# Moving a decay product from VectorE to ScalarE, and applying expert weights at the scatter instead of at the end

## The chip, the cores and the metric

The kernel runs on one core of a Trainium2 chip. The metric is the device time of one execution in microseconds. Several engines work side by side, each on its own list of instructions, in order: PE (TensorE, matmul), DVE (VectorE), ACT (ScalarE), POOL (GpSimd) and SP (SyncE, here only issuing DMAs). They wait for each other through semaphores. An instruction that waits holds up everything behind it on its own engine.

## The reference, cut to what matters

The input is 8 sequences of 512 positions with 128 features. There are two layers, each with a normalisation, a mixer and a feed-forward part:

- Layer 0: a gated recurrence (three 128x128 projections, logs and exponentials, a scan over time) and an fp8-rounded 128x128 product.
- Layer 1, mixer: a bidirectional state-space model with 4 heads of 64 channels in chunks of 128 positions. For each direction and chunk, `states = B^T (x * dt * decay)`, where `decay` has one value for each position and head. The output is gated with `silu(z)`, divided by its root mean square over 256 channels (a sum of squares for each position), and projected.
- Layer 1, feed-forward: a mixture of 8 experts, of which each position takes the best 2 by its logits. With the two logits l1 >= l2 the weights are `w1 = 1/(1 + exp(l2 - l1))` and `w2 = 1 - w1`. The result is `x + mixer + w1 * expert_1(xn) + w2 * expert_2(xn)`.

## The kernel before, in words

There are three stages.

**Rounds** (`round_(n)`, n = 0 to 8, one function of that name on each of PE, DVE, ACT and POOL). Round n works on several sequences at once: layer 0 of one sequence (`l0_*`), convolution and routing of the next (`conv`, argument c = n + 1), the eight chunk steps ("units" u = 0 to 7, both directions in turn) of sequence n, and gate, norm and projection of sequence n - 1 (`gate`). The order on each engine is written out by hand in its `round_`. For a unit u:

- DVE multiplies inputs with decays (`mx_decayed`, L987: `xdd <- xdt * ea`, one tensor_tensor of 128x256). It does this one unit ahead.
- PE makes the new state from `xdd` (`mx_unit`, L583) and the segment sums (`mx_segments`, L546).
- ACT takes their exponential (`mx_decay`, L1548), and DVE masks it (`mx_decay`, L1008: `mm_`). PE multiplies with it (`mx_within`, L563) and shifts the carried part in (`mx_shift`, L591).
- POOL scales the old state (`mx_carried`, L1779: `stt_`), and DVE adds it (`mx_state`, L1030).

Also in a round: DVE picks the two experts of each position (`route_picks`, L1213 to L1223, 14 small instructions, each waiting for the one before), PE ranks them, and DVE makes the slot numbers and two columns of the scattered rows (`route_slots`, L1229 to L1235). POOL scatters the rows (`scatter`, L1848, 4 DMAs between each two carried states). DVE scales layer 0's numbers for fp8 (`l0_quantise`, L873 to L880, tile `magic`), and POOL rounds them (`l0_round`, L1731: `xqr`), which it must do before its `mx_carried` of the round. ACT squares the gated output (`mx_squares`, L1552), PE sums both halves of 128 channels with eight one-column matmuls between those of a convolution (`mx_squares`, L607), and DVE, POOL and PE go on to the norm and `mx_project` (L620). DVE adds neighbours' terms (`mx_neighbours`, L1035) and the skip term (`mx_skip`, L1000), on which PE's next convolutions (`mx_conv`, L480) wait.

Round 7 also lays out the experts' tiles (`plan_*`). There DVE subtracts the two best logits of all sequences (L1241), ACT takes the exponential (L1611) and DVE makes the weights at the end of the round (`pick_weights`, L1288 to L1290).

**Experts** (`experts`, 72 tiles of 128 rows in slots). For each tile: an SP load of `xe`, PE transpose, first product (L781), ACT silu, DVE product (L1296), PE transpose and second product (L790, L798), a DVE copy to `ye` (`ex_result`, L1310), and a POOL scatter of the unweighted rows to `pairs` (L1861). `ex_rows` (L1303) gives the target rows.

**Sums** (`combine`). SP loads the two rows of each position of all eight sequences (512 KB each, L381). For six sequences DVE adds `weight * row` with eight scalar_tensor_tensor of 128x128 each (L1338); for sequences 3 and 7 POOL does it with two products (L1749) and two sums (L1754) of 128x512. SP stores each sequence (L326), in order.

## Time and profile before

| | |
|---|---|
| median of 3 runs | 670.48 us (670.33 to 670.82) |
| the profiled execution itself | 668.53 us |
| its span, from first to last instruction | 666.1 us |
| mean granted TensorE clock | 0.923 of full speed |
| prologue and round 0 | to about 99 us |
| rounds 1 to 8 | 99 to 512 us, 54.3 us each for rounds 2 to 5 |
| experts | 512 to 632 us |
| sums | 632 to 666.1 us |

The profiled execution's time is its span and 2.4 us around it. Busy shares of the whole span mix these stages, so each stage has to be read by itself. In a timeline, `[2.87 <-ACT ...]` behind an instruction says that its engine sat idle for 2.87 us before it and whose signal ended that. The difference of two start times on one engine is what an instruction really costs its queue; the printed durations of neighbours overlap a little.

### The profile page before, as it was taken

The page shows a single profiled execution, that of the slowest core. Times are in us where ns is not written, and L with a number is a line of the kernel's source. Part 1 is how long each engine was busy: PE and PEld are TensorE (multiplying, and loading weights), DVE is VectorE, ACT ScalarE, POOL GpSimd, SP SyncE. Part 2 cuts the span into 40 slices and gives each one's busy share as a digit, 9 for nine tenths or more (in the row PEclk, how much of TensorE's full clock was granted, in tenths as well). Part 3 has the DMA queues.
Part 4 walks back from the last instruction along what each step waited for, and adds up shares of the span by engine and source line. Part 5 has one row for each costly group of instructions (what it writes and reads, how often), then busy time and mean ns, then how long its engine had stood idle before and what let it go on. Part 6 is the DMA issues. An engine that isn't in the chain of part 4 may idle for free.

```text
span 666.1 us, 11484 instructions
## 1 busy us (share of the span) xinstructions
PE 549.2 (82%) x3050; PEld 391.8 (59%) x3066; DVE 479.0 (72%) x1237; ACT 347.5 (52%) x679; POOL 336.8 (51%) x427
## 2 busy tenths in 40 slices
PE   3048778989989999998998998997888999999900
PEld 1034664766767666676676776775666666666600
DVE  3756658797997997898799799858862444444447
ACT  3628557375566566756747556524313545544500
POOL 5634823830870772383195077074411767667733
PEclk9659779899999999999999999999897999999955
DMA  6400000000000010000000005000200222222165
GB/s 207 87 0 1 32 0 1 28 6 1 10 26 1 0 34 1 1 28 5 2 18 18 0 5 194 27 26 16 58 1 17 79 77 75 74 75 79 41 209 169
DMA packets 33646, 28.83 MB, mean 43 GB/s; under 512 B 7856, under 2 KB 30770, under 8 KB 33345
## 3 DMA queue, kind: packets, MB, share of 16 engines
q1 hardware_dynamic: 28992, 19.20, 10.1%
q0 software_dynamic: 4608, 9.07, 4.1%
q8 instruction: 22, 0.36, 0.2%
q14 instruction: 24, 0.19, 0.1%
HBM read 17.03 MB, written 11.75 MB: 43 GB/s over the span
## 4 chain that ended last, share of the span: by engine, by line
PE 40%; DVE 23%; POOL 17%; issue 12%; ACT 5%; DMA 1%; DVEq 0%; POOLq 0%; ACTq 0%; SPq 0%
PE bank L781 9%; PE bank L480 7%; POOL slots L1848 7%; PE bank L798 5%; DVE front L978 4%; DVE x_all L1338 3%; PE bank L790 2%; POOL nb L1772 2%; POOL stt_ L1779 2%; PE bank L409 2%; DVE st L854 2%; PE bank L513 2%; POOL rstd L1725 2%; DVE mm_ L1008 1%; PE bank L769 1%
## 5 line engine op out<-in xcount | busy, mean ns | idle before, releaser
L480 PE MATMUL bank<-uT_hi,wc 128*128 128x512 f32 x256 | 88.2, 450 | 7.6 <-DVE w_in L1000 4.4
L1861 POOL DMA_INDIRECT pairs<-zs,to_row x72 | 71.6, 994 | 29.0 <-issue 27.2
L1848 POOL DMA_INDIRECT slots<-xr,slot x64 | 70.2, 1097 | 17.4 <-issue 17.4
L1296 DVE TENSOR_TENSOR xqr<-magic,bank 128x256 f32<-128x256 f32 x72 | 30.3, 421 | 61.9 <-ACT magic L1655 60.9
L781 PE MATMUL bank<-work,xnT 128*128 x144 | 73.8, 594 | 0.0
L1722 POOL TENSOR_TENSOR vpe<-mv,eps 128x4 f32<-128x4 f32 x16 | 4.0, 249 | 132.1 <-DVE mv L860 132.0
L480 PEld LDWEIGHTS bank<-uT_hi,wc 128*128 128x128 f32 x256 | 49.7, 200 | 19.1 <-DVE w_in L1000 5.0
L1008 DVE SCALAR_TENSOR_TENSOR mm_<-bank,gm 128x512 f32<-128x512 f32 x64 | 43.8, 684 | 20.3 <-ACT bank L1548 20.1
L1548 ACT ACTIVATE bank<-bank 128x512 f32<-128x512 f32 x64 | 37.6, 587 | 37.6 <-PE bank L546 37.5
L1655 ACT ACTIVATE magic<-bank 128x256 f32<-128x256 f32 x72 | 27.7, 384 | 56.5 <-PE bank L781 56.5
L798 PE MATMUL bank<-work,xqs 128*128 x288 | 44.7, 278 | 0.1
L978 DVE SCALAR_TENSOR_TENSOR front<-praw,tapc,front 128x511 f32<-128x511 f32 (+2 forms) x48 | 43.0, 908 | 1.1
L563 PE MATMUL bank<-mm_,xdt 128*64 128x128 f32 (+1 forms) x512 | 42.9, 289 | 0.0
L563 PEld LDWEIGHTS bank<-mm_,xdt 128*64 128x64 f32 x512 | 27.2, 138 | 21.1 <-issue 20.7
L1506 ACT ACTIVATE front<-bank,cb 128x512 f32<-128x512 f32 x16 | 11.0, 689 | 54.5 <-PE bank L480 54.5
L798 PEld LDWEIGHTS bank<-work,xqs 128*128 128x128 f32 x288 | 37.8, 191 | 1.2 <-issue 0.4
L480 PE MATMUL bank<-uT_lo,wc 128*128 128x512 f32 x128 | 36.9, 411 | 0.0
L578 PE MATMUL bank<-state,front 128*128 128x256 f32 x96 | 31.1, 406 | 6.6 <-DVE yo L1018 3.1
L546 PE MATMUL bank<-right,left 128*128 128x512 f32 x64 | 36.3, 567 | 0.0
L591 PE MATMUL bank<-cst,yo 128*128 128x128 f32 (+1 forms) x192 | 33.7, 300 | 0.0
L1779 POOL TENSOR_TENSOR stt_<-state,ea 128x256 f32<-128x256 f32 x32 | 23.4, 731 | 19.3 <-DVE state L1026 14.7
L583 PE MATMUL bank<-xdd,btm 128*128 128x256 f32 x96 | 29.2, 386 | 1.9 <-issue 1.9
(244 smaller groups left out, 1463.5 us busy)
## 6 DMA issues: line engine op xcount, KB each, us to landing
xe<-slots SPq DMA_DIRECT2D x72, 66.0 KB, 1.8
x_all<-in_x SPq DMA_DIRECT2D x8, 256.0 KB, 5.5
work<-in_w SPq DMA_DIRECT2D x1, 2048.0 KB, 7.8
wc<-pairs SPq DMA_DIRECT2D x4, 512.0 KB, 5.5
out<-x_all SPq DMA_DIRECT2D x8, 256.0 KB, 2.6
pairs<-zs,to_row POOLq DMA_INDIRECT x72, 2.5
slots<-xr,slot POOLq DMA_INDIRECT x64, 2.4
work<-in_w SPq DMA_DIRECT2D x1, 1024.0 KB, 9.9
```

Of the source, the lines that this page charges most:

```text
L480: mm = nc.tensor.matmul(ps[:], one, u[:, first + k:first + k + S], start=(part == 0 and k == 0), stop=(part == 2 and k == len(w) - 1))
L546: nc.tensor.matmul(seg_ps[:], left[n % 2][:, u, :], right[n % 2][:].rearrange("p h l -> p (h l)"), start=True, stop=True).then_inc(seg_mm, 1)
L563: mm = nc.tensor.matmul(y_ps[ct][row:row + HDIM, first:last], xdt[n % 2][:, d, c, h * HDIM:(h + 1) * HDIM], mm_[:, u % 2, h, first - lo:la ...
L591: mm = nc.tensor.matmul(y_ps[ct][:, first:last], yo[:, u % 2, ct * P:(ct + 1) * P], cst[:, IDENT, first - lo:last - lo], start=False, stop ...
L781: nc.tensor.matmul(bank[2 + n % 2][:], xeT[:, n % 2, :], ws1[:, bass.ds(e, 1), :].rearrange("p a f -> p (a f)"), start=True, stop=True).th ...
L798: mm = nc.tensor.matmul(bank[6 + n % 2][:, 0:D], hidT[:, n % 2, f * P:(f + 1) * P], ws2[:, bass.ds(e, 1), f, :].rearrange("p a d -> p (a d)"),
L978: v.scalar_tensor_tensor(rows[:, k:S], praw[:, q, 0:S - k], tapc[:, q, TAPS - 1 - k:TAPS - k], rows[:, k:S], ALU.mult, ALU.add).then_inc(t ...
L1008: v.scalar_tensor_tensor(mm_[:, u % 2, :, :], seg_ps[:].rearrange("p (h l) -> p h l", h=HEADS), 1.0, gm[:, d, c, :].unsqueeze(1).to_broadc ...
L1548: act(seg_ps[:], seg_ps[:], ACT.Exp).then_inc(dec_r, 1)
L1779: g.tensor_tensor(stt_[:, d, :].rearrange("p (h q) -> p h q", h=HEADS), state[:, d, :].rearrange("p (h q) -> p h q", h=HEADS), ea[n % 2][: ...
L1848: g.indirect_dma_start(slots_d, bass.IndirectOffsetOnAxis(ap=slot[:, k, j:j + 1], axis=0), xr[:, j, :], None).then_inc(scattered, 16)
L1861: g.indirect_dma_start(pairs_d, bass.IndirectOffsetOnAxis(ap=to_row[:, n, :], axis=0), ye[:, n, :], None, bounds_check=B * S * TOP - 1, oo ...
```

## The change

1. The product `xdd <- xdt * ea` goes from DVE to ACT. It becomes four activations of 128x64, one for each head, with the decay as the per-partition scale. ACT does units 0 and 1 at the end of the round before, and units 2 to 5 right behind `mx_decay` of units 1 to 4.
2. The weights are made in every round (`route_exp` on ACT, `route_weights` on DVE, ahead of `l0_quantise`). The first weight travels in a column of the scattered rows. The experts' results are multiplied at the copy out of PSUM with (second choice or not, 1 or 0) - w1, so with -w1 for a first choice and with w2 for a second. The sums at the end are then one subtraction and one addition of 128x512 for each sequence, all on DVE; POOL has none.
3. On DVE `route_picks` comes before `mx_decay(n, 1)`; the two columns of the rows are filled there too.
4. POOL adds the two halves of the squares (one tensor_tensor of 128x512), and PE sums with four matmuls instead of eight, which start four convolution matmuls later (`LATE`).

```diff
+LATE = 4
-PICKED, RANKED, ROUTED = 14, 16, 20
+GAPPED, PICKED, WEIGHED, RANKED, ROUTED = 15, 17, 19, 21, 23
...
 # PE, mx_squares(n, q)
-                    pe.wait_ge(sq_r, 2 * n + 2)
+                    pe.wait_ge(sq_sum, n + 1)
...
-                if q < NT * CT:
-                    j, ct = q // CT, q % CT
-                    mm = nc.tensor.matmul(l0a_ps[:, j:j + 1], skip[n % 2][:, ct, j * P:(j + 1) * P], cst[:, ONES, 0:1],
-                                          start=(ct == 0), stop=(ct == CT - 1))
+                if q < NT:
+                    mm = nc.tensor.matmul(l0a_ps[:, q:q + 1], skip[n % 2][:, 0, q * P:(q + 1) * P], cst[:, ONES, 0:1],
+                                          start=True, stop=True)
...
-                    mx_conv(c, 1, (lambda q: mx_squares(n - 1, q)) if gate else None)
+                    mx_conv(c, 1, (lambda q: mx_squares(n - 1, q - LATE)) if gate else None)
...
 # DVE, round_
                 if units:
                     mx_state(n, 0)
-                    ahead(1)
+                if conv:
+                    route_picks(c)
+                if units:
                     mx_decay(n, 1)
-                if conv:
-                    route_picks(c)
...
                 if gate:
                     mx_mean(n - 1)
+                if conv:
+                    route_weights(c)
                 if l0:
                     l0_quantise(l)
...
                 if conv:
-                    mx_decayed(c, 0)
                     mx_decay(c, 0)
-                if n == B - 1:
-                    pick_weights()
...
 # DVE, end of route_picks, then route_weights
+                then(route, at, v.tensor_tensor(gap[:], best[:, 1, :], best[:, 0, :], ALU.subtract))
+                if b > 1:
+                    v.wait_ge(scattered, 16 * NT * TOP * (b - 1))
+                then(route, at, v.tensor_scalar(xr[:, :, D], xr[:, :, D], float(TOP * S), None, ALU.add))
+                then(route, at, v.tensor_copy(xr[:, :, D + 1], low[:, 0, :]))
+
+            def route_weights(b):
+                at = [ROUTED * (b - 1) + PICKED]
+                v.wait_ge(gap_exp, b)
+                then(route, at, v.tensor_scalar(denom[:], gap[:], 1.0, None, ALU.add))
+                then(route, at, v.reciprocal(xr[:, :, D + 2], denom[:]))
...
 # DVE, ex_rows and ex_result
+                v.scalar_tensor_tensor(signed[:, n, :], xe[:, n, D + 1:D + 2], tile_rev[:, bass.ds(i, 1)],
+                                       xe[:, n, D + 2:D + 3], ALU.not_equal, ALU.subtract).then_inc(row_r, 1)
...
-                v.tensor_copy(ye[:, n, :], bank[6 + n % 2][:, 0:D]).then_inc(ye_r, 1)
+                v.wait_ge(row_r, i + 1)
+                v.tensor_scalar(ye[:, n, :], bank[6 + n % 2][:, 0:D], signed[:, n, :], None, ALU.mult).then_inc(ye_r, 1)
...
 # DVE, combine
+                for b in range(B):
                     v.wait_ge(pair_in[b], 16)
+                    rows = x_all[:, b * NT:(b + 1) * NT, :]
+                    v.tensor_tensor(rows, rows, pair[b][:, :, 0, :], ALU.subtract).then_inc(sum1, 1)
+                    v.wait_ge(sum1, b + 1)
+                    v.tensor_tensor(rows, rows, pair[b][:, :, 1, :], ALU.add).then_inc(sum2, 1)
...
 # ACT
+            def route_exp(b):
+                s.wait_ge(route, ROUTED * (b - 1) + GAPPED)
+                act(gap[:], gap[:], ACT.Exp).then_inc(gap_exp, 1)
+
+            def mx_decayed(n, u):
+                d, c, _ = unit(u)
+                s.wait_ge(xdt_r, 4 * n + 4)
+                s.wait_ge(ea_r, n + 1)
+                s.wait_ge(st_mm, 6 * n + u - 1)
+                for h in range(HEADS):
+                    own = slice(h * HDIM, (h + 1) * HDIM)
+                    one = act(xdd[:, u % 2, own], xdt[n % 2][:, d, c, own], ACT.Copy, scale=ea[n % 2][:, 4 + d, c, h:h + 1])
+                one.then_inc(xdd_r, 1)
...
 # ACT, round_
                     mx_decay(n, 1)
+                    mx_decayed(n, 2)
...
                     exponentials()
                 if units:
                     mx_decay(n, 2)
+                    mx_decayed(n, 3)
+                if conv:
+                    route_exp(c)
                 if l0:
                     l0_exp1(l)
...
                     mx_decay(c, 0)
+                    mx_decayed(c, 0)
+                    mx_decayed(c, 1)
...
 # POOL, first in round_ and in last
+            def mx_squares(n):
+                g.wait_ge(sq_r, 2 * n + 2)
+                g.tensor_tensor(skip[n % 2][:, 0, :], skip[n % 2][:, 0, :], skip[n % 2][:, 1, :], ALU.add).then_inc(sq_sum, 1)
```

## Rows read from the trace of the kernel before

**Rows 1.** Busy by stretch: length, PE, PEld, DVE, ACT, POOL us (instructions), PE clock, DMA share, GB/s.
```profile
207.70:262.00 54.30, 50.48 (x302) 36.88 (x303) 48.35 (x117) 34.45 (x56) 27.71 (x30) 1.00 0.03 11
...
512.00:632.00 120.00, 117.87 (x633) 77.68 (x633) 55.08 (x213) 60.50 (x211) 82.31 (x138) 1.00 0.26 71
...
644.00:648.00 4.00, 0.00 (x0) 0.00 (x0) 3.96 (x12) 0.00 (x0) 1.59 (x2) 0.50 1.09 348
...
117.10:120.70 3.60, 3.59 (x9) 2.81 (x10) 3.60 (x6) 0.00 (x0) 3.60 (x4) 0.50 0.00 0
```

**Rows 2.** Timeline of DVE in round 3: start us, us, line, operation [idle before].
```profile
212.81 0.69 DVE L1008 SCALAR_TENSOR_TENSOR mm_<-bank,gm 128x512 f32<-128x512 f32 x1 [2.87 <-ACT bank L1548]
...
216.56 1.42 DVE L1035 SCALAR_TENSOR_TENSOR skip<-nb,dcol,skip 128x512 f32<-128x512 f32 x2
...
220.78 0.68 DVE L1008 SCALAR_TENSOR_TENSOR mm_<-bank,gm 128x512 f32<-128x512 f32 x1
...
225.33 1.12 DVE L1235 COPY xr<-low 128x4 f32<-128x4 f32 x1
...
246.31 0.42 DVE L1030 TENSOR_TENSOR state<-stt_,bank 128x256 f32<-128x256 f32 x1 [0.49 <-POOL stt_ L1779]
```

**Rows 3.** Timeline of POOL in round 3.
```profile
223.80 1.27 POOL L1731 TENSOR_TENSOR xqr<-xqs,magic 128x512 f32<-128x512 f32 x1 [0.94 <-DVE magic L880]
...
245.54 0.63 POOL L1779 TENSOR_TENSOR stt_<-state,ea 128x256 f32<-128x256 f32 x1
```

**Rows 4.** Timeline of ACT in round 3.
```profile
218.06 0.69 ACT L1504 ACTIVATE xs<-bank,cb 128x512 f32<-128x512 f32 x1 [1.87 <-PE bank L480]
...
220.06 0.58 ACT L1548 ACTIVATE bank<-bank 128x512 f32<-128x512 f32 x1
...
242.89 0.37 ACT L1537 ACTIVATE prefix_hi<-bank,cst 128x128 fp32r<-128x128 f32 x1
```

**Rows 5.** Groups of instructions: busy us, mean ns of one | idle us before.
```profile
L987 DVE TENSOR_TENSOR xdd<-xdt,ea 128x256 f32<-128x256 f32 x48 | 24.6, 512 | 0.0
...
L1425 ACT ACTIVATE xn<-x_all,offset,rstd 128x128 f32<-128x128 f32 x32 | 13.1, 480 | 7.2 <-POOL offset L1727 7.2
...
L1661 ACT ACTIVATE xnT<-bank 128x128 f32<-128x128 f32 x72 | 19.7, 273 | 10.1 <-PE bank L769 9.6
...
L900 DVE TENSOR_TENSOR scans<-scans,work 128x512 f32<-128x512 f32 x8 | 5.5, 692 | 0.3
```

**Rows 6.** Timeline of DVE in round 0.
```profile
58.53 0.48 DVE L873 TENSOR_SCALAR xqs<-xq,inv_hi 128x512 f32<-128x512 bf16 x1
...
63.70 1.41 DVE L1000 SCALAR_TENSOR_TENSOR skip<-bank,dcol,xs 128x512 f32<-128x512 f32 x2
```

**Rows 7.** Timeline of ACT in round 0.
```profile
59.62 1.28 ACT L1555 ACT_TABLE_LOAD   x1
```

**Rows 8.** Timelines of PE, rounds 1 and 3.
```profile
117.11 3.78 PE L480 MATMUL bank<-uT_hi,wc 128*128 128x512 f32 x8 [3.20 <-DVE w_in L1000]
...
227.30 2.11 PE L480 MATMUL bank<-uT_hi,wc 128*128 128x512 f32 x8 [0.60 <-DVE w_in L1000]
```

**Rows 9.** Timelines of PE and DVE where rounds 7 and 8 end.
```profile
477.99 1.95 PE L607 MATMUL bank<-cst,skip 128*128 128x1 f32 x16 [1.09 <-ACT skip L1552]
...
501.10 3.21 PE L607 MATMUL bank<-cst,w_in 128*128 128x1 f32 x16 [3.31 <-ACT w_in L1552]
...
475.16 0.17 DVE L1288 TENSOR_SCALAR denom<-weight 128x32 f32<-128x32 f32 x1
...
475.98 1.29 DVE L1052 TENSOR_TENSOR yg<-skip,zs 128x512 f32<-128x512 f32 x2
```

**Rows 10.** The sums: timelines of DVE and POOL, and the stores (KB each, us to landing).
```profile
641.79 16.22 DVE L1338 SCALAR_TENSOR_TENSOR x_all<-wc,weight,x_all 128x128 f32<-128x128 f32 x32 [8.04 <-DMA wc<-pairs]
...
652.31 2.08 POOL L1749 TENSOR_TENSOR front<-front,weight 128x512 f32<-128x512 f32 x2 [1.09 <-DMA front<-pairs]
...
out<-x_all SPq DMA_DIRECT2D x8, 256.0 KB, 2.6
```

More of the change, by code:

```diff
@@ L223, in build @@
         slot = sb("slot", [P, TOP, NT], U32)
-        best = sb("best", [P, TOP, TILES])
-        weight = sb("weight", [P, TOP, TILES])
-        denom = sb("denom", [P, TILES])
+        best = sb("best", [P, TOP, NT])
+        gap, denom = (sb(n, [P, NT]) for n in ("gap", "denom"))
+        signed = sb("signed", [P, DEEP, 1])
         count = sb("count", [P, E])
@@ L248, in build @@
         ye = zs[1][:].rearrange("p a (c d) -> p (a c) d", d=D)
-        rooms = {True: iter([front[:, q * NT * TOP * D:(q + 1) * NT * TOP * D] for q in range(2)]),
-                 False: iter([wc[:, q * NT * TOP * D:(q + 1) * NT * TOP * D] for q in range(FOLDED)]
-                             + [xdt[q][:, 0, :, :].rearrange("p c n -> p (c n)") for q in range(DIRECT)])}
-        pair = [next(rooms[q in POOL_SUMS]).rearrange("p (t k w) -> p t k w", t=NT, k=TOP) for q in range(B)]
+        rooms = ([wc[:, q * NT * TOP * D:(q + 1) * NT * TOP * D] for q in range(4)]
+                 + [xdt[q][:, 0, :, :].rearrange("p c n -> p (c n)") for q in range(2)]
+                 + [front[:, q * NT * TOP * D:(q + 1) * NT * TOP * D] for q in range(2)])
+        pair = [one.rearrange("p (t k w) -> p t k w", t=NT, k=TOP) for one in rooms]
         ld_x0, ld_x, ld_a, ld_b, out_st = sem("ld_x0"), sem("ld_x"), sem("ld_a"), sem("ld_b"), sem("out_st")
@@ L291, in build @@
         carried = sem("carried")
[L292 to L294 removed]
+        sum1, sum2, spare_r = (sem(n) for n in ("sum1", "sum2", "spare_r"))
+        per_batch = {1: [sq_sum, pf_hi, pj_mm, ea_mm, ea_r, ms_mm, ms_r, rms_r],
                      2: [pf_r, dt_s, g_mm, gm_r, fd_mm, sk_r, nb_r, nbs_r, ya_r, yg_r, sq_r, tm_r, tap_s, raw_r],
@@ L320, in store @@
             def store(b):
-                if b in POOL_SUMS:
-                    sp.wait_ge(sum_p, 4 * (POOL_SUMS.index(b) + 1))
-                else:
-                    sp.wait_ge(sum2, NT * (sum(q not in POOL_SUMS for q in range(b)) + 1))
+                sp.wait_ge(sum2, b + 1)
                 sp.dma_start(out[b].rearrange("(t p) d -> p t d", p=P),
@@ L616, in mx_project @@
                 if n >= B - 1:
-                    pe.wait_ge(plan, 2)
+                    pe.wait_ge(plan, 1)
                 for j in range(NT):
@@ L666, in round_ @@
                 if conv:
-                    mx_conv(c, 1, (lambda q: mx_squares(n - 1, q)) if gate else None)
+                    mx_conv(c, 1, (lambda q: mx_squares(n - 1, q - LATE)) if gate else None)
                 elif gate:
-                    for q in range(NT * CT):
+                    for q in range(NT):
                         mx_squares(n - 1, q)
@@ L750, in last @@
                 mx_shift(B, STEPS - 1)
-                for q in range(NT * CT):
+                for q in range(NT):
                     mx_squares(B, q)
@@ L1070, in round_ @@
                 c, l = n + 1, n + 1
-                def ahead(u):
-                    if not units:
-                        return
-                    if u < STEPS - 2:
-                        mx_decayed(n, u)
                 if gate:
@@ L1240, in plan_padding @@
                 v.wait_ge(total_mm, 1)
-                then(plan, at, v.tensor_tensor(weight[:, 1, :], best[:, 1, :], best[:, 0, :], ALU.subtract))
                 then(plan, at, v.tensor_tensor(count[:], l0b_ps[:, 0:E], centred[:], ALU.subtract))
@@ L1282, in plan_tiles @@
                 assert at[0] == PLANNED
-            def pick_weights():
-                at = [PLANNED]
-                v.wait_ge(gap_exp, 1)
-                then(plan, at, v.tensor_scalar(denom[:], weight[:, 1, :], 1.0, None, ALU.add))
-                then(plan, at, v.reciprocal(weight[:, 0, :], denom[:]))
-                then(plan, at, v.tensor_tensor(weight[:, 1, :], weight[:, 1, :], weight[:, 0, :], ALU.mult))
             def ex_product(i, n, first):
@@ L1608, in round_ @@
                     mx_decay(n, 6)
-                if n == B - 1:
-                    s.wait_ge(plan, 1)
-                    act(weight[:, 1, :], weight[:, 1, :], ACT.Exp).then_inc(gap_exp, 1)
                 if units:
@@ L1832, in last @@
             def last():
+                mx_squares(B)
                 mx_rms(B)
```

59 lines of the change are left out of this document (13 added, 46 removed).

## The prediction

> **What bounds the kernel now.** I read the busy times by stretch first. In a round (54.30 us) PE is busy 50.48, DVE 48.35, ACT 34.45 and POOL 27.71 [rows 1]. So PE and DVE are both nearly full, and the order of waits decides what a change is worth. In the experts PE is busy 117.87 of 120.00 [rows 1]: only PE work counts there, and the change has none. In the sums PE does nothing.
>
> Next I read the timelines of round 3, looking for bracketed waits. DVE has one large one: 2.87 us before the mask of unit 1, for ACT [rows 2]. The reader is to see a second, small one: 0.49 before `state` of unit 5 at 246.31, for POOL's `stt_` [rows 2]. POOL's list from `xqr` at 223.80 to the end of that `stt_` at 246.17 takes 22.37 us, and `xqr` itself waited for DVE's `magic` [rows 3]. The four carried states stand between eight scatter DMAs in that list. The cycle of a round is therefore: `magic` on DVE, 22.4 us of POOL, `state` 5 on DVE, 10 us of DVE work up to the taps, then PE and ACT to the next `magic`. DVE's own work between `magic` and `state` 5 was only half a microsecond shorter than POOL's. Whatever leaves DVE inside these 22.4 us turns into waiting for POOL.
>
> **Item 1, decays on ACT.** Removed from DVE: six products a round. One is 0.51 long on average [rows 5]. Four of six lie inside the POOL stretch or in front of a wait for ACT, and the one for unit 0 of the next sequence stands where PE's list sets the pace. Value in rounds 2 to 6: nothing, except as slack.
>
> Added to ACT: 4 activations each time. No row has this form (64 columns, scale from memory). Nearest is 0.37 for 128 columns with such a scale [rows 4]. Between 0.58 for 512 columns [rows 4] and 0.273 for 128 [rows 5] a column costs 0.8 ns, so 64 columns take 0.32. Consecutive ones overlap by 0.07 (0.48 long, 13.1/32 = 0.41 apart [rows 5]). I take 0.24 apart, 1.04 us for four. Bounds: 0.13 apart (0.273 less 64 columns and the overlap) and 0.41. For this form the Trainium skill ("ScalarE: Activation LUTs", What ACT_TABLE_LOAD costs) states 186 ns plus 0.833 ns a column, 93 ns more for a pointer operand, and 93 ns of overlap. An estimate from that page is 0.24 apart; no run here shows it yet, and the sum would be the same.
>
> Six times 0.97 is 5.8 us of ACT a round, on 34.45 of 54.30. Behind unit 1's exponential it delays two layer-0 copies and the first `xs` by 1.0; the second `xs` waits 1.87 for PE [rows 4], which covers it. If that cover goes, it costs up to 1.0 a round.
>
> **Item 2, weights every round.** `l0_quantise` now stands behind a wait for ACT's exponential, which stands behind unit 2's exponential and four activations. Everything of DVE queues behind it, and POOL's `xqr` too. Before, `xqr` started 3.02 after DVE's mask of unit 2 did (223.80 - 220.78, [rows 2, 3]). PE gives 0.8 back (item 4), so ACT's exponential of unit 2 ends at 220.64 - 0.8 = 219.84 [rows 4] and the mask starts at 219.9, 0.9 earlier. Mask and two small ones to 220.65. ACT: four activations to 220.7, exponential at most 0.27, to 220.95. Then two DVE instructions of 0.225 (the 14 picks took 216.56 - 213.41 = 3.15, where 213.41 is 212.81 + 0.60 [rows 2]): 221.4. With 2.27 for scaling, `xqr` starts at 223.7: 0.1 earlier. Over rounds 2 to 6: **-0.5**. With 0.41 apart it is 0.6 a round later (+2.5), with 0.13 apart 0.3 earlier (-2.0).
>
> Round 0 has no unit 2. There the exponential stands behind a table load that ends at 60.90 [rows 7], so scaling starts at about 61.6 instead of 58.53 [rows 6]: 3.1 later. The two columns leave the list behind it (1.12 for the copy [rows 2], 0.2 for its neighbour, so 1.3 to 1.5). `mx_skip`, for which PE waits, moves from 63.70 [rows 6] to 65.3: **+1.6**.
>
> In the experts DVE gets one 128x1 instruction and a multiply for a copy, some 0.2 us a tile, beside 120 - 55 us of idle time: 0, at worst 72 times 0.1. At the end of round 7 three instructions leave, 475.98 - 475.16 = 0.8 [rows 9]. With one in the plan (0.2) and unit 0's product (0.33), on a path where PE waits for DVE: -1.3.
>
> The sums are the large term. Before, DVE took 16.22 for four sequences with POOL working beside it [rows 10]: 4.1 each, and the end was at 666.1, where the span ends. Afterwards a sequence costs two instructions of 0.69 [rows 5], 1.44 with the wait between. All loads have landed at about 652.3, where POOL's last wait for one ends [rows 10]; they come every 1.5 us, so DVE keeps pace and finishes near 653.8. Then bytes decide. Loads and stores are 4.2 + 2.1 MB at 348 GB/s [rows 1]. About 0.3 MB of stores is through by 652.3, and the other 1.8 MB take 5.2 us, to 657.5; the last landing adds about 1.3 (half of 2.6 [rows 10]). End 658.8: **-7.3**, between -8.3 (last store by itself 2.6 behind the sums, plus a queue of 1.5) and -4 (every store drained after the sums at half rate, as in the present tail).
>
> **Item 3, picks first.** The wait of 2.87 began at 209.94, behind a product that leaves, so 17 instructions (17 x 0.225 = 3.8 us) begin at about 209.5 and the mask follows at 213.3 instead of 212.81. The 2.87 wait is gone and the neighbours start at 213.9 instead of 216.56. But the next mask still waits for ACT at 219.84: 1.8 of 2.6 turns into that wait. It also covers a stall of the picks beside POOL's sum of squares. In round 1 there is no such bound by PE: DVE gains 1.3 at `mx_skip`, PE's wait of 3.20 [rows 8] falls to 1.9. Behind the 3.20 the clock was 0.50, that is 1.2 GHz [rows 1], and eight matmuls took 3.78 instead of 2.11 [rows 8]. If it stays at 2.4 GHz, `state` 5 comes to POOL's bound: **-3.6**; if not, -2.5.
>
> **Item 4, squares.** Eight one-column passes fewer: 1.95/16 x 8 = 1.0 at full clock [rows 9], and I count 0.8 between convolution matmuls. In round 7, which PE sets, **-0.8**. POOL's sum costs 1.04 to 1.5 and lies in POOL's long wait in rounds 2 to 7. Rounds 8 and last have no cover: +1.3 against half of 1.95, so +0.3 [rows 9], and +1.3 against half of 3.21, so -0.3 [rows 9].
>
> **Sum.** +1.6 - 3.6 - 0.5 - 0.8 - 1.3 + 0.3 - 0.3 - 7.3 = -11.9. The profiled execution of 668.53 becomes 656.6. The median lies 1.95 above it, so 658.5.
>
> **Rivals.**
> - A: DVE's freed time carries through, because POOL's 22.4 us shrink once DVE's products no longer run beside them. For: DVE and POOL do hinder each other, as a copy of four columns took 1.12 [rows 2], as long as a whole POOL instruction. Against: eight scatters are half of POOL's list. Worth 0.9 a round in five rounds: 654. The Trainium skill ("GPSIMD Engine Reference", Specifications) says that POOL shares its SBUF interfaces with DVE and contends with its instructions of two SBUF inputs or in a two-port mode; by that rule the removed products (two SBUF inputs) did slow POOL, and A is what follows.
> - B: the weights' wait is dearer (0.41 apart, exponential late, round 0 with a clock drop): +0.6 x 5 + 1 = 662.5.
> - C: the tail is bound by stores, -4 instead of -7.3: 662.
> - D, slower than before: PE waits for POOL's sum inside the convolution, and its clock falls. The place is the fifth matmul of the second convolution. That convolution ends at 218.0 [rows 4]; its twelve matmuls at 2.11/8 each [rows 8] and the sixteen passes of 1.95 [rows 9] put its start at 212.9 and the fifth matmul near 214.0. ACT's squares end half a microsecond before the mask at 212.81 [rows 2], at 212.3, and POOL's sum ends between 213.4 and 213.8. It decides from about 3 us of waiting, as the 3.20 of round 1 (1.9 or less did not do it elsewhere). Twelve matmuls at half rate cost 2.5; with 3 of waiting and the 0.8 lost, 6.3 in each of six rounds less what DVE's slack covers (3): 658.5 + 20 = 678.
>
> **Chances.** Forecast 0.50 (656.5 to 661), A 0.15, B 0.17, C 0.12, D 0.04; 0.02 for the rest, half of it no change and half slower. Range 653.5 to 664, which holds A, B and C and leaves D out. About 0.2% can be told from no change here. Faster 0.94, same 0.01, slower 0.05.
>
> **What would show it.** Right: last instruction 7 us nearer to the end of the experts; DVE's sum 0.7 each; in rounds 2 to 6 DVE waiting 1 to 2 us for `stt_` before units 4 or 5 and about 1.8 for ACT before the mask of unit 2; rounds still within 0.5 of 54.3; `xqs` scaling in round 0 near 61.6; no clock loss after 117. Wrong: rounds of 53 or less without a wait for POOL, activations of over 0.35 apart, or a wait of PE at L607.

## Result, and the profile after

The changed kernel takes 660.87 us (median of four runs, 657.34 to 662.39) against 670.4 before (four runs, 668.19 to 670.82): 0.9857 of the time before, 95% interval [0.9812, 0.9902]. Timed again beside the experiments: 660.47 us, 0.9866 [0.9843, 0.9889]. The profiled execution took 660.65 us with a span of 658.8, against 668.53 and 666.1.

Busy time by stretch after the change (columns as in [rows 1]):

```profile
206.78:260.68 53.90, 49.82 (x295) 35.91 (x294) 47.47 (x115) 40.28 (x81) 27.82 (x31) 1.00 0.03 11
512.00:632.00 120.00, 117.37 (x630) 77.18 (x630) 67.79 (x281) 60.11 (x209) 81.56 (x138) 1.00 0.26 71
474.00:486.00 12.00, 10.72 (x56) 8.00 (x57) 5.50 (x11) 5.35 (x17) 4.53 (x5) 0.57 0.20 46
66.00:74.00 8.00, 7.50 (x26) 5.82 (x27) 6.33 (x8) 1.20 (x5) 7.51 (x7) 0.79 0.02 6
```

ACT has 5.8 us more in a round, as forecast, yet the round is only 0.4 shorter. Round 3 on DVE, then on POOL, then on ACT (to be laid beside [rows 2 to 4]):

```profile
219.22 0.69 DVE L997 SCALAR_TENSOR_TENSOR mm_<-bank,gm 128x512 f32<-128x512 f32 x1 [1.16 <-ACT bank L1522]
220.27 0.17 DVE L1207 TENSOR_SCALAR denom<-gap 128x4 f32<-128x4 f32 x1 [0.21 <-ACT gap L1526]
...
226.30 0.42 DVE L1019 TENSOR_TENSOR state<-stt_,bank 128x256 f32<-128x256 f32 x1 [0.26 <-POOL stt_ L1760]
...
242.53 0.69 DVE L906 TENSOR_TENSOR scans<-scans,xq 128x512 f32<-128x512 f32 x1
243.14 0.42 DVE L1007 TENSOR_TENSOR yo<-bank,ea 128x256 f32<-128x256 f32 x1
245.30 0.42 DVE L1019 TENSOR_TENSOR state<-stt_,bank 128x256 f32<-128x256 f32 x1 [1.74 <-POOL stt_ L1760]
```

```profile
211.76 1.27 POOL L1767 TENSOR_TENSOR w_in<-w_in 128x512 f32<-128x512 f32 x1 [12.87 <-ACT w_in L1541]
...
222.97 1.27 POOL L1725 TENSOR_TENSOR xqr<-xqs,magic 128x512 f32<-128x512 f32 x1 [3.55 <-DVE magic L879]
...
239.88 1.47 POOL L1836 DMA_INDIRECT slots<-xr,slot  x1 [0.30 <-issue]
241.65 1.61 POOL L1836 DMA_INDIRECT slots<-xr,slot  x1 [0.30 <-issue]
243.57 0.95 POOL L1836 DMA_INDIRECT slots<-xr,slot  x1 [0.30 <-issue]
244.54 0.62 POOL L1760 TENSOR_TENSOR stt_<-state,ea 128x256 f32<-128x256 f32 x1
```

```profile
216.60 0.69 ACT L1478 ACTIVATE xs<-bank,cb 128x512 f32<-128x512 f32 x1 [0.30 <-PE bank L478]
...
218.60 0.58 ACT L1522 ACTIVATE bank<-bank 128x512 f32<-128x512 f32 x1
219.09 1.05 ACT L1536 ACTIVATE xdd<-xdt,ea 128x64 f32<-128x64 f32 x4
220.05 0.19 ACT L1526 ACTIVATE gap<-gap 128x4 f32<-128x4 f32 x1
```

The reader is to see the cycle of the prediction closed more tightly: DVE now waits 1.74 us for POOL's `stt_` before the state of unit 5, where it waited 0.49 [rows 2]. `denom`, the first of the two weight instructions, waits only 0.21 for the exponential, because DVE has just waited 1.16 for ACT at the mask. PE waits 1.78 for the same state in each of rounds 2 to 6. In rounds 4 to 6 its clock is at 1.2 GHz for 3.4 us behind that, in rounds 2 and 3 it is not, and rounds 4 to 6 are 0.2 to 0.4 longer. PE in round 4:

```profile
299.68 0.91 PE L576 MATMUL bank<-state,front 128*128 128x256 f32 x2 [1.79 <-DVE state L1019]
```

```profile
300.00:303.50 3.50, 3.50 (x16) 2.36 (x15) 3.26 (x16) 2.30 (x3) 2.02 (x5) 0.51 0.02 5
```

Round 0 (to [rows 6, 7]), DVE and PE:

```profile
61.67 0.17 DVE L1207 TENSOR_SCALAR denom<-gap 128x4 f32<-128x4 f32 x1 [2.50 <-ACT gap L1526]
...
65.69 1.41 DVE L989 SCALAR_TENSOR_TENSOR skip<-bank,dcol,xs 128x512 f32<-128x512 f32 x2
```

```profile
66.50 2.59 PE L478 MATMUL bank<-uT_hi,wc 128*128 128x512 f32 x8 [2.62 <-DVE skip L989]
...
119.14 2.12 PE L478 MATMUL bank<-uT_hi,wc 128*128 128x512 f32 x8 [1.85 <-DVE w_in L989]
```

The start of round 8 on PE (to [rows 9]), and the last sums on DVE and the end of POOL's list (to [rows 10]):

```profile
473.08 0.47 PE L544 MATMUL bank<-right,left 128*128 128x512 f32 x1 [0.94 <-DVE mm_ L997]
...
476.20 1.87 PE L606 MATMUL bank<-cst,skip 128*128 128x1 f32 x8 [1.28 <-POOL skip L1767]
```

```profile
642.03 0.69 DVE L1311 TENSOR_TENSOR x_all<-x_all,wc 128x512 f32<-128x512 f32 x1 [8.17 <-DMA wc<-pairs]
...
653.25 0.69 DVE L1313 TENSOR_TENSOR x_all<-x_all,front 128x512 f32<-128x512 f32 x1
```

```profile
635.82 0.99 POOL L1849 DMA_INDIRECT pairs<-zs,to_row  x1 [0.16 <-issue]
```

I cut the two profiled spans at the first convolution matmul of rounds 0 and 1, at the first product of the gate (DVE, `yg`) in rounds 2 to 8 and in the last part, and at the first transpose and the last result of the experts. They compare so (us; each number is a difference of two starts, except that the last stretch ends with the span):

```
                        before   after    moved   forecast
to round 0               46.05    46.62   +0.57    -
round 0                  49.21    52.10   +2.89   +1.6
round 1                  58.15    54.17   -3.98   -3.6
rounds 2 to 6           271.73   270.43   -1.30   -0.5
round 7                  50.84    49.53   -1.31   -2.1
round 8                  23.12    25.71   +2.59   +0.3
last part                 8.63     8.62    0.0    -0.3
experts                 125.72   126.33   +0.61    0
last result to the end   32.65    25.29   -7.36   -7.3
sum                     666.1    658.8    -7.3   -11.9
```

Everything ahead of the last result nets +0.1 (633.45 before, 633.51 after), where the forecast had -4.6: in this pair of profiles only the sums at the end have gained.

### The profile page after: what moved, and what is told of

It is laid out like the page before. It is cut to its first block, busy times and chain, and to the rows that moved or that the text cites. A ratio compares the mean times of both kernels' runs of the same rounds, so it can differ in the third digit from the quotient of the medians.

```text
span 658.8 us, 11605 instructions
## 1 busy us (share of the span) xinstructions
PE 545.5 (83%) x3001; PEld 387.7 (59%) x3002; DVE 476.4 (72%) x1249; ACT 394.0 (60%) x878; POOL 329.1 (50%) x427
## 4 chain that ended last, share of the span: by engine, by line
PE 39%; POOL 21%; DVE 16%; issue 15%; ACT 5%; DMA 2%; SPq 1%; POOLq 0%; DVEq 0%; ACTq 0%
PE bank L780 9%; PE bank L478 7%; POOL slots L1836 7%; PE bank L797 5%; POOL nb L1753 3%; DVE front L977 3%; POOL stt_ L1760 2%; PE bank L789 2%; PE bank L511 2%; PE bank L407 1%; POOL rstd L1719 1%; PE bank L768 1%; DVE st L853 1%; DMA front<-pairs 1%; POOL slots L1843 1%
## 5 line engine op out<-in xcount | busy, mean ns | idle before, releaser
L478 PE MATMUL bank<-uT_hi,wc 128*128 128x512 f32 x256 | 81.7, 437 | 4.5 <-DVE skip L989 2.6
L1536 ACT ACTIVATE xdd<-xdt,ea 128x64 f32<-128x64 f32 x192 | 49.6, 335 | 0.0
L561 PE MATMUL bank<-mm_,xdt 128*64 128x128 f32 (+1 forms) x512 | 45.0, 300 | 0.0
L589 PE MATMUL bank<-cst,yo 128*128 128x128 f32 (+1 forms) x192 | 35.1, 309 | 0.3 <-DVE yo L1007 0.3
L589 PEld LDWEIGHTS bank<-cst,yo 128*128 128x128 f32 x192 | 26.5, 201 | 7.9 <-issue 6.4
```

Source lines behind the costliest of these rows:

```text
L478: mm = nc.tensor.matmul(ps[:], one, u[:, first + k:first + k + S], start=(part == 0 and k == 0), stop=(part == 2 and k == len(w) - 1))
L561: mm = nc.tensor.matmul(y_ps[ct][row:row + HDIM, first:last], xdt[n % 2][:, d, c, h * HDIM:(h + 1) * HDIM], mm_[:, u % 2, h, first - lo:la ...
L589: mm = nc.tensor.matmul(y_ps[ct][:, first:last], yo[:, u % 2, ct * P:(ct + 1) * P], cst[:, IDENT, first - lo:last - lo], start=False, stop ...
L1536: one = act(xdd[:, u % 2, own], xdt[n % 2][:, d, c, own], ACT.Copy, scale=ea[n % 2][:, 4 + d, c, h:h + 1])
```

## The experiments

Each kernel was timed side by side with the kernel before; ratios are to that, with 95% intervals. The lengths of rounds come from the one profiled execution of each kernel and are measured from gate to gate as above. The changed kernel was among them:

> The changed kernel itself, unaltered, timed beside the others of this group. Expected: 0.984 to 0.988 of the kernel before, 659 to 662 us, with the same three places of loss in its trace: PE's wait for the skip of round 0 (2.6 us and matmuls at half clock behind it), about 1.7 us of DVE waiting for POOL's stt_ before the state of unit 5 in each round, and PE at half clock over most of the first 12 us of round 8.

Measured 660.47 us. Round 1, rounds 2 to 6 together, round 8 and the tail repeat within 0.2 us; round 0 took 50.64 instead of 52.10, with the same wait of 2.62.

**POOL's order.** The carried state of unit 5 is issued ahead of the second four scatters, in the changed kernel and in the one before:

```diff
 # POOL, round_
-                if conv:
-                    scatter(c, 1)
-
                 if units:
                     mx_carried(n, 5)
                 if conv:
+                    scatter(c, 1)
                     mx_right(c)
```

> The changed kernel with POOL's carried state of unit 5 issued ahead of the second four scatter DMAs instead of behind them; nothing else moves. Theory 1 (POOL's list between the rounding and this carried state, 22.2 us, sets the length of rounds 2 to 6, and the DVE time that item 1 freed is spent waiting for it): DVE's wait of 1.74 before the state of unit 5 goes, the first bound behind it is PE or DVE, rounds shorten by 1.0 to 1.5 us each, 653 to 656 us in all (-5 to -8 against the changed kernel). Theory 2 (PE's list, 49.8 busy of 53.9 plus its short waits, sets the rounds; DVE's wait is only where DVE's slack shows): the wait moves to another place, 0 to -1 us in all.

> The kernel before with the same edit as the run on POOL's order: the carried state of unit 5 ahead of the second four scatter DMAs. There DVE waited only 0.49 us for it. Theory 1 (POOL's list and DVE's own work were within half a microsecond of each other before): 0 to -0.5 us a round, 667.5 to 670 us, a quarter of what the edit gives the changed kernel; the difference of the two is what item 1 was worth and POOL hid. Theory 2 (PE sets the rounds): no change, 670 to 670.5 us, and little in the changed kernel too.

Measured: 651.31 us, 0.9723 [0.9697, 0.9749], in the changed kernel, and 666.27 us, 0.9945 [0.9919, 0.9971], in the one before. Both gain more than either expectation gave. DVE's wait before that state is gone in round 3 of the first:

```profile
225.32 0.42 DVE L1019 TENSOR_TENSOR state<-stt_,bank 128x256 f32<-128x256 f32 x1 [0.25 <-POOL stt_ L1760]
...
254.91 0.69 DVE L982 TENSOR_TENSOR gm<-bank,cst 128x512 f32<-128x512 f32 x1 [0.78 <-PE bank L511]
```

Rounds 2 to 5 take 52.05 to 52.29 us. (Round 6 takes 54.29: there the expert weights are loaded, ACT's `xr` waits 1.38 for the scatters to have read the tile, and PE waits 2.45 instead of 0.96 for `xr`.) In the kernel before, rounds fall from 54.3 to 53.6 to 54.0. The same edit is worth 1.4% of the time with the change in and 0.6% without it; and with POOL's new order in both kernels the change is worth 2.2% (0.9723/0.9945) instead of 1.3%. POOL's list bound the rounds and hid that difference, 0.9% or some 6 us.

**Item 1 undone alone**, in the changed kernel; after that the same with POOL's new order:

```diff
 # ACT: mx_decayed out of round_; DVE, behind mx_state(n, u) for u = 0 to 4:
+                    mx_decayed(n, u + 1)
```

> The changed kernel with item 1 undone alone: inputs times decays are made by DVE as before. Theory 1 (freed DVE time waits for POOL in rounds 2 to 6): rounds 2 to 6 within 0.3 us of 53.9, a little back in round 1 (0.5 to 1.5) and 0.3 in round 7, 661 to 663 us in all. Rival (item 1 carried the gain of the rounds): rounds of 54.5 or more, 664 to 667 us.

> The changed kernel with POOL's carried state of unit 5 ahead of the second four scatters, and item 1 undone. Without POOL's new order undoing item 1 made the kernel 3.7 us faster, 53.0 us a round instead of 53.9. Theory (POOL's list hid the DVE time that item 1 frees; with the list out of the way DVE sets the round and the six products of 0.42 to 0.51 us count): rounds of 52.8 to 54, longer than the 52.1 to 52.3 with the decays on ACT, 654 to 659 us in all against 651.3. Rival (item 1 costs more on ACT than it frees on DVE whatever bounds the round): rounds under 52.2, 647 to 651 us.

Measured: 656.72 us, 0.9805 [0.9776, 0.9835], and 653.18 us, 0.9769 [0.974, 0.9798]. The second lies just below the 654 to 659 of its theory. The first was a miss of every theory: with the products back on DVE the kernel is some 4 us faster (the two intervals, up to 0.9835 here and from 0.9843 for the changed kernel, do not overlap, but by little). Its round 3, on POOL and on DVE:

```profile
223.73 1.27 POOL L1724 TENSOR_TENSOR xqr<-xqs,magic 128x512 f32<-128x512 f32 x1 [2.46 <-DVE magic L879]
...
242.15 1.33 POOL L1835 DMA_INDIRECT slots<-xr,slot  x1 [0.30 <-issue]
243.79 0.96 POOL L1835 DMA_INDIRECT slots<-xr,slot  x1 [0.30 <-issue]
...
244.77 0.62 POOL L1759 TENSOR_TENSOR stt_<-state,ea 128x256 f32<-128x256 f32 x1
```

```profile
245.53 0.42 DVE L1029 TENSOR_TENSOR state<-stt_,bank 128x256 f32<-128x256 f32 x1 [0.56 <-POOL stt_ L1759]
```

Round 3 in three parts shows where (us, from the starts of the gate, of POOL's `xqr` and of DVE's state of unit 5):

```
                                gate to xqr   xqr to state 5   state 5 to gate   round
before                             16.07          22.51             15.70        54.28
after                              16.19          22.33             15.38        53.90
 decays on DVE                     15.51          21.80             15.69        53.00
 weights behind scaling            15.46          21.63             15.37        52.46
 POOL's new order                  16.19          20.51             15.59        52.29
 POOL's new order, decays on DVE   15.51          21.16             15.70        52.37
 both orders                       15.46          20.69             15.36        51.51
 both orders, decays on DVE        15.12          21.89             15.70        52.71
```

With item 1 in, `xqr` comes 0.68 later. ACT's four activations stand ahead of the weights' exponential there; but that is not all of it, for with the weights behind the skip (last two rows) item 1 still makes this part 0.34 longer. POOL's list is 0.53 longer, all of it in the eight scatters (8.96 against 8.43, see the last section), and DVE gives back only 0.31 in the third part. That is the 0.9 a round that item 1 costs here.

**The weights' place.** First behind the scaling; then behind the skip, together with POOL's new order; then the same with item 1 undone:

```diff
 # DVE, round_
-                if conv:
-                    route_weights(c)
                 if l0:
                     l0_quantise(l)
 
                 if conv:
+                    route_weights(c)        # first form
                     route_slots(c)
                     mx_skip(c, 0)
                     mx_skip(c, 1)
+                    route_weights(c)        # second form
```

> The changed kernel with DVE's two instructions for the weights (and their wait for ACT's exponential) moved from ahead of the layer-0 scaling to behind it, ahead of the slots. Theory 1 (round 0 lost 1.5 us by the wait behind the table load and 1.3 us more by matmuls at half clock behind PE's longer wait; in rounds 2 to 6 the two instructions stand ahead of POOL's rounding, which starts the list that sets the round): round 0 -2.5 to -2.8 us, rounds 2 to 6 -0.4 to -0.6 each, 655.5 to 657.5 us in all. Theory 2 (rounds are set by PE): round 0 alone, 658 to 658.5 us.

> The changed kernel with two orders altered: POOL issues the carried state of unit 5 ahead of the second four scatter DMAs, and DVE makes the weights behind the skip instead of ahead of the layer-0 scaling. With the first alone rounds 2 to 5 took 52.1 to 52.3 us and 651.3 us in all, and DVE had no wait left for POOL's list. Theory (then DVE sets the round, and each wait taken from in front of the scaling counts; in round 0 the skip, for which PE waits 2.6 us, comes 1.5 to 2 us earlier because the exponential behind the table load is no longer ahead of it, and the clock may stay): round 0 -1.5 to -3, rounds 2 to 5 -0.2 to -0.5 each, 646 to 649.5 us. Rival (PE has become the bound, or the gain of the weights' new place was only that of POOL's list, already counted): 650 to 652 us.

> The fastest version so far (carried state of unit 5 ahead of the second scatters, weights behind the skip; 643.3 us, rounds of 51.34 to 51.57) with item 1 undone. It settles what item 1 is worth once neither POOL's list nor the weights' exponential stands in the way. Theory (DVE then sets the stretch from the scaling to the state of unit 5, and three products of 0.42 to 0.51 us lie in it): rounds of 52.4 to 53, 649 to 653 us. Rival (as with POOL's order alone, 52.37 against 52.05 to 52.29, item 1 is worth 0.1 to 0.3 a round): 643.5 to 646 us.

Measured: 653.16 us, 0.9765 [0.9744, 0.9787]; 643.3 us, 0.9617 [0.9588, 0.9646]; 650.38 us, 0.9708 [0.9685, 0.9732]. In the first, rounds 2 to 6 gain 1.1 to 1.8 us each, more than the 0.4 to 0.6 expected, but the skip of round 0 is no earlier, since three small instructions stretch there beside POOL. DVE and POOL in round 0:

```profile
61.88 1.16 DVE L1206 TENSOR_SCALAR denom<-gap 128x4 f32<-128x4 f32 x1 [0.40 <-ACT gap L1525]
...
63.28 1.10 DVE L1213 TENSOR_TENSOR cum<-cum,picked 128x8 bf16<-128x8 bf16 x1
...
64.93 1.17 DVE L1217 TENSOR_SCALAR slot<-posf 128x8 uint32<-128x8 f32 x1
66.14 1.41 DVE L989 SCALAR_TENSOR_TENSOR skip<-bank,dcol,xs 128x512 f32<-128x512 f32 x2
```

```profile
61.74 1.27 POOL L1724 TENSOR_TENSOR xqr<-xqs,magic 128x512 f32<-128x512 f32 x1
63.09 1.28 POOL L1728 TENSOR_TENSOR xq<-xqr,magic 128x512 bf16<-128x512 f32 x1
64.81 1.26 POOL L1734 TENSOR_TENSOR work<-work 128x512 f32<-128x512 f32 x1 [0.45 <-ACT work L1421]
```

With the weights behind the skip PE no longer waits for it in round 0, and its convolution runs at 2.4 GHz:

```profile
62.82 0.75 DVE L989 SCALAR_TENSOR_TENSOR skip<-bank,dcol,xs 128x512 f32<-128x512 f32 x1
```

```profile
63.63 2.12 PE L478 MATMUL bank<-uT_hi,wc 128*128 128x512 f32 x8
```

Round 0 takes 47.07 us, against 50.65 and 52.10 in the two profiles of the changed kernel. This version beats both kernels by far, and the 646 to 649.5 expected of it. In it item 1 is worth 7 us by the medians, 6 by the ratios: undone, the stretch from `xqr` to the state grows from 20.69 to 21.89, the three products that lie in it. So item 1 costs 4 us with POOL's list and the weights in the way, gains 2 to 3 with POOL out of the way (there the intervals overlap a little), and 6 to 7 with both out of the way.

By stretch, what item 1 is worth is less even than these totals (us; profile of the kernel with item 1 undone less that of the one with it, a plus is a gain of item 1):

```
                             round 0  round 1  2 to 6  round 7  round 8  medians
in the changed kernel          -1.3     +3.7     -5.4    +0.8     -2.1     -3.8
with POOL's new order          -1.4     +2.1     +1.2    +0.8     -3.5     +1.9
with both new orders           +0.5     +3.5     +4.8    +0.7     -0.4     +7.1
```

Rounds 0, 1 and 8 hold differences of PE's clock that cannot be put down to item 1. Round 1 opens at 1.2 GHz in all three kernels without item 1, and its first twelve matmuls span 6.8 us there; but so they do in one kernel with item 1 (the one with direct squares, below), whose round 1 takes 56.80 against 57.86. That leaves some 1.1 of the 3.7 for item 1. Rounds 2 to 7 differ less in the clock (in some it falls for 3.4 us, which costs up to 0.4) and are the sounder part: -4.6, +2.1 and +5.6.

**Item 2 alone**, in the kernel before (items 1, 3 and 4 undone; of item 3 the columns are still filled in `route_picks`):

```diff
 # the changed kernel with these taken back; gap, route_weights, signed and combine stay
-                    mx_decayed(n, 2)        # ACT, and its five likes: DVE's again
-                    mx_squares(n - 1)       # POOL; PE: sixteen passes from the first matmul on
 # DVE, round_
+                    mx_decay(n, 1)
+                if conv:
                     route_picks(c)
-                    mx_decay(n, 1)
```

> Item 2 alone in the kernel before: weights made each round and scattered with the rows, signed in the experts, sums plain on DVE; decays on DVE, picks at their old place, squares by sixteen passes. By the terms of the prediction and the trace after: sums -7.3, round 0 +1.6 to +2.9, rounds 2 to 6 -0.1 to +0.5 each (two more DVE instructions and a wait for ACT ahead of the scaling, without what item 1 frees), experts +0.6: 664 to 667 us. Rival (items 1, 3 and 4 did nothing, the sums are the whole gain): 660 to 662 us.

Measured 665.52 us, 0.9943 [0.9924, 0.9962]; from the last result to the end 25.39 us against 32.65, round 0 with PE's wait of 2.62, rounds 2 to 6 together 272.72 against 271.73, round 8 25.83 against 23.12. The sums are worth 7.3, as expected. Rounds 0 and 8, each 2.7 longer, take most of that back.

**Item 4 undone**: first wholly, then with the late start of the passes kept:

```diff
 # PE
-                    pe.wait_ge(sq_sum, n + 1)
+                    pe.wait_ge(sq_r, 2 * n + 2)
...
-                    mx_conv(c, 1, (lambda q: mx_squares(n - 1, q - LATE)) if gate else None)
+                    mx_conv(c, 1, (lambda q: mx_squares(n - 1, q)) if gate else None)   # first kernel only
```

> The changed kernel with item 4 undone alone: sixteen passes of PE over both halves of the squares, no addition on POOL, in every round. Prediction's terms: rounds 2 to 6 nothing (POOL sets them), round 7 +0.8, round 8 -0.3 in the forecast but -1.5 to -2.6 if POOL's addition took the clock there, last part +0.3. So 659.5 to 661 us, about no change, if round 8 is told rightly by the clock; 662 to 664 us if the eight passes saved in each round count in full (1.0 each).

> The changed kernel with the squares summed by sixteen passes of PE and no addition on POOL, but the passes still start only behind the fifth matmul of the second convolution, as the changed kernel has it. With the passes behind the first matmul the kernel took 672.8 us: PE stood 0.73 us in the convolution, because the passes also wait for ACT's second layer-0 copy, which item 1's four activations had delayed by 1.05 us, and ran at half clock behind that. Theory (of item 4 it is the later start that counts, not the halved passes): no wait of PE there, clock at 2.4 GHz, rounds 2 to 6 of 53.9 to 54.4 us, 660 to 663 us in all. Rival (the passes themselves cost): half of the 12 us or more remains, 666 us or more.

Measured: 672.76 us, 1.0051 [1.003, 1.0072], slower than the kernel before, and 663.78 us, 0.9937 [0.991, 0.9964]. Round 3 of the first on PE, ACT, and the stretch behind the wait:

```profile
213.31 0.35 PE L607 MATMUL bank<-cst,w_in 128*128 128x1 f32 x2 [0.73 <-issue]
...
217.60 2.05 PE L478 MATMUL bank<-uT_lo,wc 128*128 128x512 f32 x4
```

```profile
211.60 1.05 ACT L1537 ACTIVATE xdd<-xdt,ea 128x64 f32<-128x64 f32 x4
212.55 1.24 ACT L1416 ACTIVATE work<-bank,bg 128x512 f32<-128x512 f32 x2
```

```profile
215.90:221.90 6.00, 6.00 (x22) 4.38 (x22) 0.83 (x7) 2.17 (x3) 1.50 (x4) 0.50 0.00 0
```

The passes wait for ACT's second layer-0 copy too (its bank is shared, `pre_r` in `mx_squares`). Item 1's four activations push that copy behind: the first of the pair at 212.55 ends near 213.2, PE stands 0.73 us (the profile names no releaser), and from 215.9 its clock is at 1.2 GHz. But the clock is the smaller part. The same wait stands in rounds 2, 4 and 6, and there the clock stays; this is the same stretch of round 4:

```profile
269.89 0.35 PE L607 MATMUL bank<-cst,skip 128*128 128x1 f32 x2 [0.74 <-issue]
```

```profile
272.40:278.40 6.00, 6.00 (x35) 3.83 (x34) 1.91 (x12) 3.86 (x9) 1.51 (x4) 1.00 0.00 0
```

Rounds 2, 4 and 6 take 56.05 to 56.10 all the same, and rounds 3 and 5, with the fall, 56.57 and 56.59. While PE stands it does not do the next four matmuls of the convolution. With the late start there is no wait in the convolution:

```profile
211.59 1.74 PE L478 MATMUL bank<-uT_hi,wc 128*128 128x512 f32 x5
213.17 0.31 PE L607 MATMUL bank<-cst,w_in 128*128 128x1 f32 x2
```

The four `uT_lo` matmuls that close this convolution take 2.05 in the wholly undone kernel, where the changed kernel's take 1.17. In round 4 `xqr` comes 16.85 behind the gate with the late start and 18.01 without, both at 2.4 GHz: 1.15 a round is the wait. With the late start rounds 2 to 6 take 54.8 to 55.0, not the 53.9 to 54.4 expected, although DVE waits 1.76 for POOL here too: the passes lie ahead of `xqr`, not beside POOL's list, and halving them brings it 0.67 forward. So 8 to 9 of item 4's 12 us are the later start, and 3 to 5 the halved passes (by ratios and by medians).

**The squares of round 8 and the last part** straight from ACT:

```diff
 # PE, POOL: for n >= B - 1 sixteen passes behind sq_r, no addition
+                    if added:
+                        pe.wait_ge(sq_sum, n + 1)
+                    else:
+                        pe.wait_ge(sq_r, 2 * n + 2)
```

> The changed kernel with item 4 undone only where no convolution stands beside it: in round 8 and the last part PE sums the squares with sixteen passes straight from ACT, without POOL's addition. Theory 1 (round 8 lost 2.6 us because PE's wait for POOL's addition came on top of two short waits and took the clock from 2.4 to 1.2 GHz 5 us earlier than before): round 8 gives back 1.5 to 2.6 us, 658 to 659.5 us in all, and the last part gives 0.3 back. Theory 2 (the clock falls there through PE's waits before the squares, 0.76 and 0.94 us, whatever the squares do): sixteen passes at half clock take 1.9 us longer than eight, the addition's 1.3 goes, so +0.3 to +0.6 us.

Measured 660.9 us, 0.9869 [0.9842, 0.9897]: no change; the wait for POOL is gone, but the clock falls all the same, and sixteen passes take 3.57 instead of 1.95 [rows 9]:

```profile
476.07 3.57 PE L617 MATMUL bank<-cst,skip 128*128 128x1 f32 x16
```

Over the 14 profiles (13 kernels) round 8 took 22.07 to 23.6 us in four (before, item 1 undone, weights behind scaling, POOL's order with item 1 undone) and 25.16 to 25.95 in ten. In five of the ten PE sums round 8's squares without POOL, as before. The clock is at 1.2 GHz for some 3.5 us in the four and for some 10 in the ten, behind waits that differ little. That the change lengthened round 8 is therefore not shown.

## Why the prediction was right, and where it was not

The time came out at 660.87 where 658.5 was forecast, just inside the likeliest case's own range (up to 661); the terms were less good than the sum. In part that is luck. Between the two profiles the span fell 7.3 where the sum gave 11.9, and all of it in the sums at the end; the medians fell 9.5, because the profile before was 1.9 faster than its median and the one after only 0.2. And item 1 would have cost much more without the late start of item 4, to which the forecast gave no worth.

- Sums: right in size and in mechanism. DVE takes 0.69 an instruction, the last starts at 653.25 and ends 0.1 behind the 653.8 of the forecast, and the end is at 658.8, as the count of bytes gave; the count was made for rounds of unchanged length, and ahead of the sums their length did not change. Item 2 alone shows the same 7.3. What was not tested is how much of it is POOL's absence and how much the cheaper form.
- Round 0: the wait for the exponential behind the table load moved the skip as forecast: PE waits 2.62 instead of 1.14. The term lacked the convolution's matmuls at half clock behind it, +1.3 (2.59 and 1.91 for twelve against 2.13 and 1.08). That price the text had only in rival B. The wait does not decide it: in two of nine profiles with this same wait of 2.62 the clock stayed, in that of the kernel with direct squares for one:

```profile
66.85 2.11 PE L478 MATMUL bank<-uT_hi,wc 128*128 128x512 f32 x8 [2.62 <-DVE skip L1000]
```

- Round 1: -3.98 for -3.6. PE's wait fell from 3.20 to 1.85 (1.9 forecast), and the eight matmuls behind it take 2.12: the clock stayed. (The rows that the forecast names give 1.3 + 1.67, or 3.0; the rest of its 3.6 is not worked out.) That the shorter wait kept the clock is not shown. With POOL's new order it fell behind the same wait, and with item 2 alone it stayed behind 2.91:

```profile
118.89 3.68 PE L478 MATMUL bank<-uT_hi,wc 128*128 128x512 f32 x8 [1.84 <-DVE w_in L989]
```

```profile
120.25 2.12 PE L478 MATMUL bank<-uT_hi,wc 128*128 128x512 f32 x8 [2.91 <-DVE w_in L1000]
```

- Rounds 2 to 6: "whatever leaves DVE inside these 22.4 us turns into waiting for POOL" is what the wait of 1.74 and the two runs on POOL's order show; the list took 22.33. `xqr` came 16.19 behind the gate, 0.12 later than before instead of 0.1 earlier, and the third part, not counted, gave 0.3 in rounds 2 and 3 and nothing in rounds 5 and 6, where PE's clock falls behind its wait for that state. Before the mask of unit 2 DVE waits 1.16 for ACT, not 1.8.
- Item 1, "as slack: nothing": the activations are 1.05 us for four, as forecast. The price of the activation on the Trainium skill's page ("ScalarE: Activation LUTs", What ACT_TABLE_LOAD costs) gave the same, and the mean of 335 ns over all 192 agrees (186 + 0.833 x 64 + 93 is 332). But the step "it delays two layer-0 copies and the first `xs` by 1.0; the second `xs` covers it" looked only at the `xs`. It missed that PE's squares wait for the second of those copies. Nothing was lost because item 4's late start moves the passes behind it; the prediction named that start in rival D alone, and gave it no worth.
- Item 4: mis-sized. In round 7 I gave it 0.8; with the sixteen passes back that round takes 49.64 and 49.66 instead of 49.53, so 0.1, and this is the 0.8 by which round 7 fell short (-1.31 for -2.1). In rounds 2 to 6 the sum had it only inside item 2's term, as an exponential 0.8 earlier, which came to 0.1 a round. Given item 1 it is worth 12 us: in rounds 2 to 6 of the profiles 4.1 for the halved passes and 6.9 for the late start, of which some 6 are PE's wait and 1 its clock.
- Round 8: +2.59 for +0.3, with the clock at 1.2 GHz over most of its first 12 us. By the forecast's own sign (no clock loss after 117) this was a miss; whether the change is its cause stays open.
- Item 3 was not tried by itself.
- Rivals B and C: B's clock drop in round 0 came, its dearer activations and late exponential did not (0.21 of wait in rounds 2 to 6). Still the place that the change gave the weights is not free: behind the scaling, rounds 2 to 6 are 1.1 to 1.8 shorter each. C's stores did not bind.
- Rival D had the right mechanism, for another wait and at another length: in the run without item 4, the 0.73 us inside the convolution were followed by 1.2 GHz over 6 us in rounds 3 and 5, where I had asked for 3 of waiting, and by no fall in rounds 2, 4 and 6. And the price was mostly the wait itself. No length of the wait divides the cases here (0.73, 1.78, 1.84 and 2.62 each with a fall and without, 2.91 without); in the kernel before too the clock fell at 481.0 behind waits of only 1.91 and 1.09.
- Rival A (DVE's products slow POOL): refuted. With the products back on DVE POOL's list is shorter, 21.80 against 22.33. By the rule of the Trainium skill ("GPSIMD Engine Reference", Specifications), that two SBUF inputs on DVE contend with POOL, it should have been longer. The rule does show in single instructions (last section), not in this sum.
- Not foreseen: 0.6 in the experts (below), and 0.57 before round 0, which is scatter from one execution to another: that point lay between 45.68 and 46.95 in all fourteen.

## To carry to other kernels

When two engines take turns within half a microsecond, offloading one buys nothing until the other's list is reordered: look first for work on the partner that nobody waits for (here four scatter DMAs ahead of a product that DVE needed) and move it behind; it was worth 9 us, as much as the whole change. What an offload is worth is not one number: item 1 came to -4, +2 or +7 us with the order around it. A term that rests on the clock holding or falling is uncertain by 1.3 us (a convolution) to 3 us (the start of a round) here, whatever the wait. Small instructions that wait for another engine belong behind whatever a third engine waits for, not ahead of it. And for each engine that gets new work, list every semaphore that its later instructions raise, not only the next row's wait: the one that mattered was a bank shared with sums of squares.

## What the hardware showed that I had not expected

- An indirect DMA takes POOL 0.96 us to issue, but 1.47 and 1.61 in the rows above: the second ends at 243.26, when DVE's 128x512 instruction with two inputs at 242.53 ends (243.22). With the products back on DVE, two of eight stretch, to 1.21 and 1.33. Over all 14 profiles, 179 of 896 such issues take more than 1.15 us, and 99 of these end 0.03 to 0.11 behind a 128x512 DVE instruction of this kind (`scans<-scans,...`) that began 0.42 to 0.89 into the issue. Where it began within the first 0.23 (56 issues), none took more than 1.03; 13 where it began near 0.8 took 0.96 all the same. So the length of POOL's list (22.33, 21.80, 21.63) hangs on where it lies against DVE's instructions. The Trainium skill ("SBUF — State Buffer", SBUF: two separate sides) says that DVE with two SBUF inputs takes the shared ports only against a POOL operation that reads SBUF, and that scatter descriptors are held up by DVE's 2-port operations; these rows fit a hold-up by a plain instruction with two inputs (the scatter takes its row numbers from an SBUF tile), though no run here isolates it.
- The other way round, DVE's `denom` of 128x4 takes 1.16 instead of 0.17 and ends with POOL's `xqr` (63.04 and 63.01); `cum` and `slot` likewise. The same section of the Trainium skill calls the port pair an exclusive lock, held for the whole instruction, and the rows agree.
- The experts take 126.3 to 126.5 us in the nine profiles in which POOL adds squares in the rounds (half of the passes gone from PE's program), and 125.6 to 125.8 in the five without. PE's idle at the turns of its expert loop is mostly 0.38 to 0.45 in eight of the nine, against 0.23 to 0.38 in the five. But in the ninth (direct squares) it is 0.26 to 0.34, and the experts take 126.5 all the same. So neither the idle at the turns nor its cause is an explanation yet.
- Between executions of one kernel the spread is up to 7.6 us (663.79 to 671.38, the kernel before), as large as several terms of the sum. Two profiles of the changed kernel differ by 1.5 us in round 0 alone, behind the same wait.
